# One more step in each reciprocal square root, and the output stores issued from another queue

**Trace summary.** The page is one execution under the profiler, slowest core; times in us unless marked ns, Lnnn a source line. Parts: engine busy times, 40 slices in busy tenths (PEclk is TensorE's granted clock), DMA queues, the critical chain, the costliest instruction groups (busy, mean ns, idle before and its releaser), DMA issues.

```text
span 2811.5 us, 52781 instructions; the slowest of 8 cores (2799.8 to 2811.5 us)
## 1 busy us (share of the span) xinstructions
PE 2399.4 (85%) x17792; PEld 1682.7 (60%) x17792; DVE 1570.0 (56%) x5250; ACT 610.1 (22%) x1633; POOL 63.1 (2%) x85
## 2 busy tenths in 40 slices
PE   2778988888888889888889889888888898888897
PEld 1556665666656666656666556666566666566665
DVE  4536556555565565565565565555655555655653
ACT  1222212222122222122222122221222221222211
POOL 3310000000000000000000000000000000000000
PEclk7999999999999999999999999999999999999999
DMA  9950000000000000000000000000000000000000
GB/s 148 133 81 4 28 31 31 31 24 9 31 31 31 31 9 23 31 31 31 31 7 25 31 31 31 29 3 31 31 31 31 9 24 31 31 31 31 8 9 31
DMA packets 76409, 90.56 MB, mean 32 GB/s; under 512 B 56432, under 2 KB 56560, under 8 KB 76144
## 3 DMA queue, kind: packets, MB, share of 16 engines
q0 software_dynamic: 57136, 20.06, 6.8%
q1 hardware_dynamic: 19008, 67.12, 6.5%
HBM read 73.67 MB, written 33.55 MB: 38 GB/s over the span
## 4 chain that ended last, share of the span: by engine, by line
PE 42%; DVE 28%; issue 10%; DVEq 7%; DMA 5%; ACT 5%; ACTq 2%; POOL 0%; POOLq 0%
PE pb L546 13%; PE pb L525 12%; PE pb L535 11%; DVEq L654 7%; DVE hT L555 4%; DMA wu_sb<-wub 4%; PE pb L333 3%; DVE X L427 3%; DVE tt L234 2%; ACT x1T L257 2%; DVE ui L236 2%; DVE bn_B L245 2%; DVE tt L233 2%; ACTq L654 2%; ACT x1T L261 2%
## 5 line engine op out<-in xcount | busy, mean ns | idle before, releaser
L546 PE MATMUL pb<-x3T,wu_sb 128*128 128x256 bf16 x6144 | 830.8, 280 | 130.2 <-DVE hT L555 115.9
L535 PE MATMUL pb<-x3T,wg_sb 128*128 128x256 bf16 x6144 | 800.0, 273 | 55.9 <-DVE x3T L513 34.9
L525 PE MATMUL pb<-wd_sb,hT 128*128 128x512 bf16 x3072 | 811.6, 390 | 0.0
L546 PEld LDWEIGHTS pb<-x3T,wu_sb 128*128 128x128 bf16 x6144 | 597.0, 100 | 258.1 <-issue 177.5
L535 PEld LDWEIGHTS pb<-x3T,wg_sb 128*128 128x128 bf16 x6144 | 586.6, 98 | 269.9 <-issue 97.9
L540 ACT ACTIVATE hT<-pb 128x256 bf16<-128x256 f32 x768 | 293.0, 382 | 1799.0 <-PE pb L535 1615.2
L555 DVE TENSOR_TENSOR hT<-hT,pb 128x256 bf16<-128x256 bf16 x768 | 322.5, 420 | 628.5 <-PE pb L546 621.6
L525 PEld LDWEIGHTS pb<-wd_sb,hT 128*128 128x128 bf16 x3072 | 307.6, 101 | 223.8 <-issue 31.1
L333 PE MATMUL pb<-x1T,wq_sb 128*128 128x256 bf16 x256 | 40.6, 310 | 84.4 <-DVE x1T L324 84.3
L427 DVE SCALAR_TENSOR_TENSOR X<-pb,rr,X 128x512 f32<-128x512 f32 x128 | 96.1, 751 | 10.8
L245 DVE BATCH_NORM_STATS2 bn_B<-pb 128x6 f32<-128x512 f32 x128 | 84.1, 693 | 31.5 <-PE pb L412 31.5
(11 more groups left out here) (77 smaller groups left out, 1383.8 us busy)
## 6 DMA issues: line engine op xcount, KB each, us to landing
X<-x SPq DMA_DIRECT2D x64, 512.0 KB, 3.7
out<-X SPq DMA_DIRECT2D x64, 512.0 KB, 2.9
wg_sb<-wgb POOLq DMA_DIRECT2D x24, 256.0 KB, 14.9
wu_sb<-wub POOLq DMA_DIRECT2D x24, 256.0 KB, 15.7
wd_sb<-wdb POOLq DMA_DIRECT2D x24, 256.0 KB, 15.2
wq_sb<-wqT POOLq DMA_DIRECT2D x1, 256.0 KB, 7.1
wk_sb<-wkT POOLq DMA_DIRECT2D x1, 256.0 KB, 18.2
wv_sb<-wvT POOLq DMA_DIRECT2D x1, 256.0 KB, 20.1
```

The costliest lines, as they stand in the source:

```text
L525: mm(lambda E, j=j, jp=jp, lb=lb, dh=dh, dbk=dbk: E.matmul(bank[dbk][:], hT[:, jp * 256 + lb * 128: jp * 256 + (lb + 1) * 128], wd_sb[:, j ...
L535: mm(lambda E, j=j, dc=dc: E.matmul(bank[2][:, 0:256], wg_sb[:, j * 1024 + dc * 128: j * 1024 + (dc + 1) * 128], x3T[:, dc * 256:(dc + 1) ...
L546: mm(lambda E, j=j, dc=dc: E.matmul(bank[3][:, 0:256], wu_sb[:, j * 1024 + dc * 128: j * 1024 + (dc + 1) * 128], x3T[:, dc * 256:(dc + 1) ...
```

**Starting point.**

| What | Value |
| --- | --- |
| Time, median of 3 runs (range) | 2813.81 us (2812.76 to 2814.94) |
| The profiled execution: its time; its span on the slowest core, 1 | 2813.03 us; 2811.5 us |
| TensorE (PE) busy | 2399.4 us, 85% |
| VectorE (DVE) busy | 1570.0 us, 56%, 5250 instructions |
| ScalarE (ACT) busy | 610.1 us, 22% |
| GpSimd (POOL) busy | 63.1 us, 2%, all of it in the first slices |
| Mean granted TensorE clock | 0.965 on core 1, 0.965 to 0.969 on all |
| Chain that ended last: PE, DVE, issue, DVEq | 42%, 28%, 10%, 7% |
| TensorE idle before the up matmuls (L546) | 130.2 us, of which 115.9 us ended by DVE `hT` |
| TensorE idle before the q, k, v projections (L333) | 84.4 us, of which 84.3 us ended by DVE `x1T` |

**Task.**

```python
x = x + layernorm(attn(layernorm(x)))        # x: (32, 2048, 1024) float32
x = x + layernorm(ffn(layernorm(x)))
# attn: k, v, q = projections of x to M = 128; then, token by token,
#   out_t = state @ q_t;  state = 0.99 * state + 0.01 * outer(v_t, k_t);  y = out @ Wo.T + bo
# ffn:  h = silu(x @ wg.T) * (x @ wu.T);  y = h @ wd.T      (hidden size 3072, int weights / 127)
# layernorm(x) = (x - mean(x)) / sqrt(var(x) + 1e-5), over the last axis
```

**Modification.** The bit trick of the reciprocal square root is split into two VectorE steps: the int32 view of the variance is first copied to a float32 tile, and the multiply-add then reads this float32 value. Each of the five calls per tile so has one more step, and as a step of a queue it also takes one place of `AQ` or `EPI_REST`. The two output stores of each tile are issued by GpSimd's queue in place of SyncE's.

```diff
@@ rsqrt_step_list
                 lambda: P.emit("dve", lambda E: E.tensor_scalar(u[:, cs], vsrc, eps, None, ALU.add), reads=vkeys, writes=(ku,)),
-                lambda: P.emit("dve", lambda E: E.tensor_scalar(i_[:, cs], u[:, cs].bitcast(I32), -0.5, MAGIC, ALU.mult, ALU.add), reads=(ku,), writes=(ki,)),
+                lambda: P.emit("dve", lambda E: E.tensor_copy(t_[:, cs], u[:, cs].bitcast(I32)), reads=(ku,), writes=(kt_,)),
+                lambda: P.emit("dve", lambda E: E.tensor_scalar(i_[:, cs], t_[:, cs], -0.5, MAGIC, ALU.mult, ALU.add), reads=(kt_,), writes=(ki,)),
@@ emit_F
                 EPI_REST.append(lambda lb=lb, gb=gb: P.emit(
-                    "sp", lambda E: E.dma_start(outd[gb, cidx * C:(cidx + 1) * C, :], Xc[:, lb * D:(lb + 1) * D]),
+                    "pool", lambda E: E.dma_start(outd[gb, cidx * C:(cidx + 1) * C, :], Xc[:, lb * D:(lb + 1) * D]),
                     reads=(xk(lb),)))
```

**After the run.** Change in run time: -3.9%.

The changed kernel takes 2702.42 us (median of 9 runs). In some executions of either kernel a whole die is granted a lower clock; the ratio compares those without, which for the changed kernel lie between 2700.1 and 2706.41 us. Against the kernel before the ratio is 0.9605, with a 95% interval of 0.9592 to 0.9617: 3.95% less, or about 111 us of 2813. It is faster although VectorE executes 160 more instructions (5410 against 5250).

What follows compares the result with a forecast made beforehand. The prediction took TensorE to wait twice per tile for VectorE's in-order queue, for x1T and hT. Gains of 42 (x1T copies), 10 (short waits) and 27 (clock) sum to 79 us, or 2735 us, range 2690 to 2800.

Steps and rivals of the forecast that it cites:

- The sum, 79 us: Whole kernel: 42 us from earlier x1T copies, 10 from hidden short waits, 27 from the clock, giving 2735 us.
- The x1T copies, said to end 1.3 us earlier: TensorE's first wait per tile: 2.19 us saved, 0.24 and some 0.65 of reordering given back; 42 us over 32 tiles.
- The clock, 27 us: After the x1T wait: shorter, broken-up idle time keeps TensorE's clock up in about half of the tiles, another 27 us.
- The wait for hT, "no net change": TensorE's second wait, near 1087 us: three small steps come in, a statistics step goes out, no net change.
- Short waits hidden, 10 us: Attention steps: their later shift hides another 0.2 to 0.5 us of short waits per tile, about 10 us.
- Five instructions per tile, at most 38 us: VectorE: five more small steps of 0.24 us per tile over 32 tiles, 38 us if all lie on the path.
- The stores, 1 to 3 us: Output stores: tens of us before their buffer is read into again; moving them costs only 1 to 3 us at the end.
- The rival: Moved steps collide with later waits, no stall shrinks, all five added steps lie on the path: 2852 us; slower 0.12.

**Why the prediction was right, and where its sum was off.**

**The main cause.** The change is faster because each step added to the reciprocal square root takes a place in a queue that is drained by count, and not through the instruction or the stores. The place in the epilogue's list pushes the first residual apply, 2.19 us of VectorE work, from ahead of the x1T copies to behind the next product hT. With one empty step there, and nothing else changed, the kernel took 2715.3 us, about 97 us less than before: TensorE's idle time ahead of the q projection fell by 63.5 us (84.4 to 20.9), and its busy time by 29.0 us (2399.4 to 2370.4). Behind that wait the clock now stayed up in every tile (before, 29 stretches of about 3.4 us at half speed, called dips here, stood behind it, and after none); behind the later wait for hT the dips rose from 10 to 23. Five empty steps and no instruction took 2681.2 us.

**The sum, 79 us, against 111 measured.** The spans of the profiled executions lie 106.6 us apart. By their idle and busy times the earlier x1T copies brought 39.7 us (forecast 42), the wait for hT 38.1 us (forecast 0), the short waits cost 19.2 us (forecast a gain of 10), and the clock brought 48.6 us (forecast 27), 107 us together. So the way was the one forecast, but two terms were too small by 38 and 22 us and one too large by 29; that the sum missed by no more than 32 us is in part luck.

**The x1T copies, said to end 1.3 us earlier, 42 us in all: right.** From the start of the hT product of the block before to the q projection it was 1048.20 - 1039.71 = 8.49 us before and 1014.94 - 1007.97 = 6.97 us after, 1.5 us less, or 49 us over 32 tiles. The idle time ahead of the q projection fell by 53.8 us, and that ahead of the transposes it depends on rose by 14.1 us. The forecast gave back some 0.65 us per tile for the xhat and the transpose that the first norm's place moves. This shows too: the two waits together were 84.2 us with one empty step in the epilogue and 104.3 us with all five, 0.63 us more per tile.

**The clock, 27 us: right in kind, about half of what it brought.** The forecast let the clock stay up in half of the tiles, which is 16 dips of 1.7 us. Counted on the slowest core, 29 dips behind the wait for x1T and 10 behind the wait for hT became none and 5, which is 34 x 1.7 = 58 us at most; TensorE's busy time fell by 48.6 us. The rows behind the forecast: after TensorE had been busy 2.09 of 6.00 us the clock fell, and in the new order, after 2.48 of 4.90 us, it did not. The Trainium skill, "TensorE: Matmul & The Clock Gate", section "Terms", gives half rate as the gated level. The trace agrees: with one empty step in the epilogue's list, a stretch behind the wait for hT was granted 0.55 of 2.4 GHz, so nearly all of it lay at the 1.2 GHz level, and eight up matmuls in it took 1.86 us where eight gate matmuls behind it took 1.04 us.

**The wait for hT, "no net change": wrong.** The forecast let three small steps come in ahead of the product hT that TensorE waits for, and one statistics step go out, and called that even. Three small steps did come in, about 0.7 us; but three steps went out, the second statistics operation, the aggregation and the first step of the next reciprocal square root, about 1.2 us. From product to product it was 1086.54 - 1081.03 = 5.51 us before and 1051.65 - 1046.65 = 5.00 us after. The wait fell from 2.46 to 1.93 us in one tile of each kernel, and the idle time before the up matmuls from 130.2 to 92.1 us. With places in the first norm's and the epilogue's list only the smallest of the three steps went behind the product, the wait was 2.39 us, and the kernel took 2717.2 us. Going from one place to five gained 34 us (2715.3 to 2681.2 us), of which 27.9 us is TensorE's busy time (2370.4 to 2342.5), with 23 dips down to 5. So this gain needs the attention norm's two lists or that of the norm ahead of the FFN. The place in that last list stands behind the product that is waited for and can't shorten this wait; how much each list brings was not tried separately.

**Short waits hidden, 10 us: wrong.** The wait of about 0.7 us in the attention steps went (22.2 to 1.4 us in all), but a wait of the v transpose for ScalarE came (0.7 to 31.6 us) and one before the output projection grew (9.0 to 18.1 us). An empty step in the first norm's list alone, which moves these steps, brought nothing: 2816.9 us, 1.0016 (1.0005 to 1.0027) of the time before.

**Five instructions per tile, at most 38 us: right as a bound.** Five empty steps without the instructions took 2681.2 us and the change 2702.4 us, 21 us apart (19 us by the ratios), of which the stores' queue may be some 3.7 us: about 0.5 us per tile, two of the five steps of 0.24 us. The Trainium skill, "VectorE: DVE Perf Modes", section "Rules for kernel authors", says to minimize the count of chained operations and not their semaphores. The trace agrees that each operation has a price, 0.24 us from start to start for a small one; but one empty step that changed the order was worth 97 us here, five times as much as those instructions.

**The stores, 1 to 3 us: about right.** Issued from GpSimd's queue alone, with nothing else changed, they took the kernel to 1.0013 (1.0002 to 1.0024) of its time, 3.7 us (0.6 to 6.8) more.

The rival, in which all added work lies on the path and no stall shrinks, is excluded. With the instructions added but no places the kernel was at 1.0026 (1.0014 to 1.0037), slower as that rival says though by 7 us and not 38, but with places it was 3.3 to 4.6% faster wherever the epilogue's list had one.

**What to carry to other kernels.**

In an in-order queue that two streams of work share, look first at what stands directly ahead of the operation that another engine waits for; here one empty step that let 2.19 us of residual work slip behind it was worth 3.4% of the kernel. Where steps are drained by count, any added or removed step is also a change of order, so try empty steps before judging an edit by its instructions. Count the clock into the price of a wait: at the two stalls each dip cost up to another 1.7 us of TensorE work. A dip avoided at one stall can turn up at the next: with the empty step in the epilogue's list 29 dips went at the first stall and 13 more stood at the second.

**What the runs showed of the hardware that was not expected.**

- The length of a stall did not alone decide whether the clock fell. In the kernel before, 30 waits for hT of 2.46 to 2.82 us were followed by 10 dips; with one empty step in the epilogue's list, 30 waits of 2.44 to 2.80 us were followed by 23. In the changed kernel the 5 dips stand behind 8 waits of 2.21 to 2.30 us, and none behind 22 waits of 1.92 to 1.93 us.
- More work can bring fewer dips. With 160 instructions added and no places, the dips fell from 39 to 26, and the kernel lost only 0.26% (0.14 to 0.37%). Why the dips fell there is not settled; the stalls were no shorter, and of 29 waits for x1T of 2.77 us or more 14 were followed by a dip, before 29 of 29.
- In the other direction, fewer dips need not mean less time: with places in the first norm and the epilogue there were 9 dips against 23 with the epilogue's alone, and the times are 2717.2 and 2715.3 us, since the waits of the transposes, of the q projection and of the v transpose had grown.
